# A graph attention layer on 8 cores: order of ScalarE's and VectorE's work in the first stage, GpSimd's last jobs before its first maximum, and 32 extra identity turns on TensorE

### What does this kernel compute?

```python
h = jnp.maximum(_layernorm(x, axis=-1), 0.0)          # x: [4096, 1024] f32
seq = (h @ W_seq).reshape(N, H, DH)                    # 16 heads of 64
score1 = jnp.einsum('nhd,d->hn', seq, a1)
score2 = jnp.einsum('nhd,d->hn', seq, a2)
scores = leaky_relu(score1[:, :, None] + score2[:, None, :], 0.2)
scores = scores + (1.0 - adj)[None, :, :] * MASK_VAL
attn = softmax(scores, axis=-1)
hidden = jnp.einsum('hij,jhd->ihd', attn, seq).reshape(N, D_IN) @ W_out + b_out
return x + elu(hidden)
```

### Which lines change?

In ScalarE's program the root of a group of tiles is issued behind the two `take_hi` of the same item in all cases; those from the eighth group on were ahead of `norm` and `take_hi` before. Tile 2 has its statistics, root and `norm` ahead of tile 1's high and low parts. Tile 1's statistics stand between the split of the weights' slices 4 and 5. GpSimd makes all 16 adjacency pieces, which are loaded in earlier items, before its first maximum, and writes the ones of `seq_y` after it. At items 32, 64 and 96, VectorE copies the finished projection out of PSUM (`take_y`, `take_b`) between its part of the maximum and the difference. The last column scores of the first chunk are taken tile by tile. TensorE turns the identity 32 times into a part of `acc` before tile 0. Two slices of the output weights are split four items later.

```diff
+WARMING = 32
-SPREAD = {0: (2, 3), 1: (4,), 2: (5, 6), 3: (7,), 4: (8, 9)} | {q: (q + 5,) for q in range(5, T - 5)}
+SPREAD = {0: (3,), 1: (4,), 2: (5, 6), 3: (7,), 4: (8, 9)} | {q: (q + 5,) for q in range(5, T - 5)}
-for i in range(2, len(SCALES)):
+for i in range(3, len(SCALES)):
     q = SPREAD_IN[SCALES[i][-1]]
-    ROOTS.setdefault((q, "behind") if i < AT_ONCE else (q + 1, "ahead"), []).append(i)
+    ROOTS.setdefault(q if i < AT_ONCE else q + 1, []).append(i)
-ADJ_AT = tuple(2 + 29 * n // 15 for n in range(ADJ_CHUNKS))
+ADJ_AT = tuple(1 + 25 * n // 15 for n in range(ADJ_CHUNKS))
-W_AT |= {3 * T + n: (4, k) for k, n in enumerate((2, 4, 11, 13, 19, 21, 26, 28))}
+W_AT |= {3 * T + n: (4, k) for k, n in enumerate((6, 8, 11, 14, 19, 22, 26, 29))}
+B0 = [(t, t + 1) for t in range(0, T - 2, 2)] + [(T - 2,), (T - 1,)]
...
-                for n in range(ADJ_CHUNKS - 1):
+                for n in range(ADJ_CHUNKS):
                     make_adj(n)
-                    if n == ADJ_CHUNKS - 3:
-                        pool.wait_ge(xn_made, T)
-                        pool.memset(seq_y[:, :, :, DH:DC], 1.0).then_inc(ones_made, 1)
                 top_of_all(0)
-                make_adj(ADJ_CHUNKS - 1)
+                pool.wait_ge(xn_made, T)
+                pool.memset(seq_y[:, :, :, DH:DC], 1.0).then_inc(ones_made, 1)
...
+                for n in range(WARMING):
+                    pe.transpose(acc[:, 3, n % 4 * P:(n % 4 + 1) * P], ident[:], ident[:])
                 turn(0, 0)
...
                 for k in range(3, K):
                     split_hi(0, k)
-                root(1)
+                    if k == 5:
+                        root(1)
...
                     if q is not None and q < T:
-                        for i in ROOTS.get((q, "ahead"), ()):
-                            root(i)
-                        if 0 < q and q + 2 < T:
+                        if q == 0:
+                            root(2)
+                        if q + 2 < T:
                             norm(q + 2)
                         if q + 1 < T:
                             for p in range(2):
                                 take_hi(q + 1, p)
-                        for i in ROOTS.get((q, "behind"), ()):
+                        for i in ROOTS.get(q, ()):
                             root(i)
-                            if q == 0 and i == 2:
-                                norm(2)
...
-                for k in range(3, K):
+                for k in range(3, 5):
                     split_lo(0, k)
                 spread(1)
+                for k in range(5, K):
+                    split_lo(0, k)
...
                     if n and n % T == 0:
                         tops(n // T - 1)
+                        if q is not None:
+                            take_y(q)
+                            take_b(q)
+                        differences(n // T - 1)
...
                     if q is not None and q < T:
+                        if q == 0:
+                            spread(2)
                         if q + 1 < T:
                             for p in range(2):
                                 take_lo(q + 1, p)
...
+                        if q == T - 1:
+                            take_b0(len(B0) - 2)
                     if q is not None:
-                        if q >= T:
+                        if q >= T and n % T:
                             take_y(q)
                             take_b(q)
```

More of the change, by code:

```diff
@@ L181 @@
 W_AT |= {2 * T + 4 + 2 * k: (3, k) for k in range(K)}
-W_AT |= {3 * T + n: (4, k) for k, n in enumerate((2, 4, 11, 13, 19, 21, 26, 28))}
+W_AT |= {3 * T + n: (4, k) for k, n in enumerate((6, 8, 11, 14, 19, 22, 26, 29))}
 WA_AT = {n + 2: c for n, (c, k) in W_AT.items() if k == K - 1 and c < NP}
 WO_HEADS = (CH[0] - 1, H0[2], H0[2] + 1, H0[2] + 2)
+B0 = [(t, t + 1) for t in range(0, T - 2, 2)] + [(T - 2,), (T - 1,)]
+B0_OF = {t: i for i, group in enumerate(B0) for t in group}
 def head_ended(u):
@@ L739, in compare @@
                     if c == 0:
-                        act.wait_ge(b0_taken, t // 2 + 1)
+                        act.wait_ge(b0_taken, B0_OF[t] + 1)
                     else:
@@ L946, in take_b0 @@
                 def take_b0(i):
-                    ts = slice(2 * i, 2 * i + 2)
-                    dve.wait_ge(y0_taken, 2 * i + 2)
+                    n, ts = len(B0[i]), slice(B0[i][0], B0[i][-1] + 1)
+                    dve.wait_ge(y0_taken, B0[i][-1] + 1)
                     if i:
                         dve.wait_ge(b0_taken, i)
-                    dve.tensor_tensor(b_prod, seq_x[:, :, ts, 0:DH],
-                                      a12[:, 1:2, :].unsqueeze(2).to_broadcast([P, CH[0], 2, DH]), ALU.mult).then_inc(b_prod_made, 1)
+                    dve.tensor_tensor(b_prod[:, :, 0:n], seq_x[:, :, ts, 0:DH],
+                                      a12[:, 1:2, :].unsqueeze(2).to_broadcast([P, CH[0], n, DH]), ALU.mult).then_inc(b_prod_made, 1)
                     dve.wait_ge(b_prod_made, i + 1)
-                    dve.tensor_reduce(bs[:, 0:CH[0], ts], b_prod, AX_X, ALU.add).then_inc(b0_taken, 1)
+                    dve.tensor_reduce(bs[:, 0:CH[0], ts], b_prod[:, :, 0:n], AX_X, ALU.add).then_inc(b0_taken, 1)
                 def take_a(c, t):
@@ L973, in tops @@
                         dve.wait_ge(warmed, 1)
-                        dve.wait_ge(b0_taken, T // 2)
+                        dve.wait_ge(b0_taken, len(B0))
                     else:
@@ L977, in tops, with differences @@
                     dve.tensor_reduce(top[:, hs], bs[:, hs], AX_X, ALU.max).then_inc(top_made, 1)
+                def differences(c):
+                    hs = slice(H0[c], H0[c] + CH[c])
                     dve.wait_ge(top_all_made, c + 1)
@@ L1104, in _ @@
                     if n == T:
-                        take_b0(T // 2 - 1)
+                        take_b0(len(B0) - 1)
                     if n and n % T == 0:
                         tops(n // T - 1)
+                        if q is not None:
+                            take_y(q)
+                            take_b(q)
+                        differences(n // T - 1)
                     elif n > T and n % T == 2:
```

### What does the profiler show before the change?

The page is one execution under the profiler, slowest core; times in us unless marked ns, Lnnn a source line. Parts: engine busy times, 40 slices in busy tenths (PEclk is TensorE's granted clock), DMA queues, the critical chain, the costliest instruction groups (busy, mean ns, idle before and its releaser), DMA issues. The chain is left out here.

```text
span 729.0 us, 18685 instructions; the slowest of 8 cores (726.0 to 729.0 us)
## 1 busy us (share of the span) xinstructions
PE 675.5 (93%) x7684; PEld 585.6 (80%) x7684; DVE 544.0 (75%) x1089; ACT 520.4 (71%) x908; POOL 47.4 (7%) x30
## 2 busy tenths in 40 slices
PE   4788878789899999999999999999899999998997
PEld 2566656567799999999999999999899999688753
DVE  5598778877697797883789776637898695788825
ACT  4445656659698788884696877637989886599714
POOL 0032331233100000000000000000000000000000
PEclk9899999999999999999999999999999999999999
DMA  8876687866433333332434334524465465000002
GB/s 254 284 257 227 226 311 263 198 245 199 133 128 131 109 105 116 103 124 81 131 97 134 117 106 132 170 78 131 146 217 175 133 203 189 17 2 2 1 2 115
DMA packets 29641, 105.56 MB, mean 145 GB/s; under 512 B 3301, under 2 KB 3301, under 8 KB 29302
## 3 DMA queue, kind: packets, MB, share of 16 engines
q1 hardware_dynamic: 29558, 104.38, 44.3%
HBM read 85.46 MB, written 18.91 MB: 143 GB/s over the span
## 5 line engine op out<-in xcount | busy, mean ns | idle before, releaser
L743 ACT ACTIVATE m<-arow,bs 128x512 int8<-128x512 f32 x512 | 321.6, 710 | 17.6 <-PE acc L614 9.9
L614 PE MATMUL acc<-vals,m 128*128 128x130 f16 x4096 | 250.7, 220 | 3.7 <-DVE vals L1031 3.6
L614 PEld LDWEIGHTS acc<-vals,m 128*128 128x128 fp8e4 x4096 | 244.5, 97 | 6.4 <-DVE vals L1031 4.4
L539 PE MATMUL yb<-wy,hT 128*128 128x260 f16 (+1 forms) x512 | 134.9, 263 | 5.9 <-DVE bs L934 5.8
L541 PE MATMUL yb<-wy,hT 128*128 128x260 f16 (+1 forms) x512 | 134.5, 263 | 0.0
L540 PE MATMUL yb<-wy,hT 128*128 128x260 f16 (+1 forms) x512 | 134.3, 262 | 0.0
L539 PE MATMUL yb<-wx,hT 128*128 128x260 f16 (+1 forms) x416 | 119.8, 288 | 13.8 <-DVE hT L899 13.7
L540 PE MATMUL yb<-wx,hT 128*128 128x260 f16 (+1 forms) x416 | 119.6, 288 | 0.0
L541 PE MATMUL yb<-wx,hT 128*128 128x260 f16 (+1 forms) x416 | 119.4, 287 | 0.0
L762 ACT ACTIVATE vals<-prod 128x520 f16<-128x520 f32 x128 | 75.4, 640 | 43.0 <-PE acc L614 21.8
L1031 DVE SCALAR_TENSOR_TENSOR vals<-vals,prod 128x520 f16<-128x520 f16 x128 | 84.3, 700 | 17.1 <-ACT vals L762 17.1
(11 more groups left out here) (143 smaller groups left out, 750.8 us busy)
## 6 DMA issues: line engine op xcount, KB each, us to landing
hT<-hT_by_tile SPq DMA_DIRECT2D x87, 512.0 KB, 3.9
seq_y<-x SPq DMA_DIRECT2D x32, 512.0 KB, 6.7
hT_by_tile<-hT SPq DMA_DIRECT2D x20, 512.0 KB, 3.8
hidT<-adj SPq DMA_DIRECT2D x16, 512.0 KB, 7.3
arow<-a_by_head SPq DMA_DIRECT2D x16, 256.0 KB, 4.5
wst<-w_out SPq DMA_DIRECT2D x8, 512.0 KB, 4.5
hT_by_tile<-prod SPq DMA_DIRECT2D x6, 512.0 KB, 3.8
hT_by_tile<-hid SPq DMA_DIRECT2D x6, 512.0 KB, 3.5
```

The costliest lines, as they stand in the source:

```text
L539: pe.matmul(y, left[:, 0, k, :], hi[:, k, c0:c1], start=k == 0, stop=False)
L614: i = pe.matmul(acc[:, it, m * 2 * DC:(m + 1) * 2 * DC], mask[:, j, it * P:(it + 1) * P], vals[:, u % V_SLOTS, j, m].rearrange("p x d -> p ...
L743: i = act.activation(m1[:, u % M1_SLOTS, j, :].bitcast(I8), arow[:, h % AROW_SLOTS, :], ACT.Sign, bias=bs[:, h, b * BLK + j:b * BLK + j + 1])
```

### How fast was the old version?

| | us |
|---|---|
| median of 3 runs (lowest, highest) | 731.49 (731.43, 732.08) |
| profiled execution, its own time | 731.16 |
| its span, slowest core | 729.0 |
| TensorE busy with matmuls in the span | 675.5 (93%) |
| VectorE busy | 544.0 (75%) |
| ScalarE busy | 520.4 (71%) |
| GpSimd busy | 47.4 (7%) |
| TensorE busy from 60 to 80, of 20.0 | 18.03 (VectorE 16.74, DMA share 0.80) |
| TensorE busy from 80 to 100, of 20.0 | 16.16 (VectorE 15.79, DMA share 0.77) |
| TensorE busy from 380 to 500, of 120.0 | 119.86 (VectorE 83.48, DMA share 0.37) |

### What was expected?

The prediction took TensorE as nearly always busy from about 196 us, leaving gains in the first stage and at chunk seams. Its terms, 10 + 4 + 5 = 19 us, led from 731.5 to 712.5 us, range 704 to 723.

### Did it help?

Run time went down by 1.3%.

The changed kernel takes 721.99 us (median of 4 runs, 721.34 to 723.14), the kernel before 731.46 us in the same comparison (730.64 to 732.08). The ratio is 0.9873, with a 95% interval of 0.9855 to 0.9891. That is 9.5 us, just under half of the 19 us that I had forecast, near the upper edge of my range.

What follows compares the result with a forecast made beforehand.

Steps and rivals of the forecast that it cites:

- the sum: Whole kernel: 10 us in the first stage, 4 us at the start, 5 us at the first seam, together 19 us.
- the gain would reach the end almost in full: Whole kernel: TensorE is nearly always busy from about 196 us, so earlier gains should reach the end almost in full.
- First stage, forecast 10 us after the start: First stage: with the root behind norm and high part, about 10 of TensorE's 18.3 us waiting for low parts go.
- The start, forecast 4 us: Before tile 2: its norm comes some 3 us earlier, TensorE's 4.68 us gap shrinks and may keep the clock; 4 us.
- The seams, forecast 5 us: First seam: copies no longer wait for GpSimd's maximum (three waits, 5.8 us), and the clock at 0.50 after it; 5 us.
- The slower rival: First stage: DMA can't deliver faster, low parts come no earlier, the 32 turns delay tile 0; 734 us, chance of slower 0.04.

### Why the prediction missed half of its gain

**The main cause of the gain.** The change makes the kernel 9.5 us faster (721.99 against 731.46 us), because ScalarE now issues the root of the variance behind the norm and the high part of other tiles. Before, ScalarE idled some 3.4 us ahead of most roots until VectorE had the variance, and TensorE got the low parts late, by 1.40 and 0.50 us in turn. (Each value of a turned tile is split into two f16 numbers, the high and the low part.) With the roots alone put ahead again the changed kernel took 737.41 us, 15.4 us more, and the stretch from the sixth to the last tile of the first stage went back from 117.7 to 131.9 us; before it was 132.0 us. The rest of the change, without the new place of the roots, thus makes the kernel 6 us slower than before. The Trainium skill, page "Perfetto Trace Analysis", section "Tensor Engine Instruction", says that ScalarE, VectorE and GpSimd are strict first-in first-out. By that rule an instruction that waits holds back all behind it, and the trace agrees: in the kernel before, a norm began 0.11 us behind the root ahead of it (94.81 behind 94.70 us), after 3.40 us in which ScalarE ran nothing.

**The main cause of the shortfall: what the sum left out.** I wrote that the gain would reach the end almost in full, and gave the moved splits of the output weights no term at all. This is the step that failed with the largest price. They cost most of what was missing: with them alone put back the kernel took 717.03 us, 5.0 us less. In the last chunk ScalarE does, for one unit of values after another, 8 compares (4.99 us) and the high parts of the values (1.16 us). With the change it has no gap from 492 to 525 us, and three splits of 1.04 us each stand in that stretch; the copies came late, TensorE stood 3.98 us, and the clock fell to 0.57 for 4 us. With the old places the first of these splits ran ahead of the stretch, where ScalarE idles 1.41 us without it, and both the wait and the loss of the clock were gone. The move did shorten one wait for a copy early in the last chunk, from 2.47 to 1.33 us, but it brought the one of 3.98 us and another of 1.72 us. With these splits and the old order at the second and third seam both put back the kernel took 716.14 us.

**First stage, forecast 10 us after the start.** The mechanism was right, the size too small: it gave 14.3 us from the sixth tile on, 12.0 us from the seventh. I had counted one wait for nearly every pair of tiles; the 20 waits are two for nearly every pair (1.40 and 0.50 us). They fell from 18.3 to 7.9 us. I had capped the gain by VectorE's busy share (15.79 of 20.0 us) and by DMA. VectorE rose to 19.45 of 20.0 us busy from 60 to 80 us, and to 16.90 to 19.42 us in the next three stretches of 20 us, so it could do more than I had assumed.

**The start, forecast 4 us.** I had counted on a gap of TensorE ahead of tile 2 and on half clock behind it. The second tile's projection did begin 3.9 us earlier and at full clock (22.57 against 26.45 us). But by the sixth tile 0.1 us of lead was left on the slowest cores, and by the seventh it was 2.4 us (53.98 against 56.36 us). The idle time moved rather than went away: from 20 to 50 us TensorE was busy for 24.2 us before and 24.1 us now. The clock that was kept from 24 to 30 us was lost from 40 to 44 us (0.62 and 0.53, where it was 1.00). ScalarE waited for variances as long as before (12.1 against 12.5 us from 20 to 50 us; 4.21 us at 36.8 us as at 38.5 us before). So the step that failed is the belief that a gap closed on TensorE at 24 us is a gain in full, while ScalarE's roots still wait for VectorE's statistics. VectorE in turn waited 5.5 us for high parts from ScalarE in these 30 us, so no single engine is shown to set the pace. The 32 turns of the identity are worth nothing here: without them the time was 722.04 us. They keep the clock (1.00 from 22 to 24 us, 0.50 without them), and it isn't TensorE's clock that bounds this stretch. Start and first stage together came to 14.4 us against my 14. That is luck: the start gave less and the rest more.

**The seams, forecast 5 us.** A seam is the point where one chunk of heads ends and the next begins; there the maximum over all nodes is taken. I had counted on copies out of PSUM that no longer wait for the maximum, at 5.8 us in three waits, and on a clock kept at the first seam. This step failed: the first seam gave 2.1 us and the other two cost 1.4 us. Only 3.3 of the 5.8 us lay behind a seam at all (2.74 us behind the first, 0.59 us behind the third); the third wait, 2.46 us, lay in the last chunk, 22 us behind the third seam. At the first seam the stretch from the last tile's copy to the difference fell from 5.18 to 3.08 us. GpSimd gave 2.0 us of that: before, on six cores, it began its first maximum as late as 1.4 to 2.7 us after the reduction on VectorE had ended, and 7.1 to 7.9 us after its own last multiplication of adjacency; with the change it began 0.1 us after the reduction. Column scores taken tile by tile gave 0.7 us, and the copies that now stand ahead of the difference cost 0.6 us. TensorE's wait of 2.74 us is gone and its clock stays at 1.00, where it was at 0.50 from 192 to 194 us; yet from the first difference to the second reduction the kernel takes only 0.4 us less. No run puts the order of the copies at the first seam back alone. With the adjacency loads alone put back to later items, the maximum came 9.6 us after its reduction began on the slowest core, and the kernel took 728.88 us, 6.9 us more than with the change. That GpSimd needs its time between the two kinds of work bears on a sentence of the Trainium skill, page "GPSIMD Engine Reference", section "Instruction dispatch": the first call of newly loaded code costs about 6 us more, with no instruction visible in the profile. Here the gap was 5.9 to 8.6 us, and it came at each change between multiplication and maximum, so the trace agrees in size; no run here shows what, if anything, is loaded in it.

At the second and third seam there was nothing to win, as VectorE waits there only 0.5 to 0.6 us for GpSimd's maximum. What I had taken for a copy waiting for the maximum was, once moved ahead, a difference waiting for the projection: at the second seam it came 2.54 us instead of 0.84 us behind the reduction. Putting the old order back at these two seams took 1.7 us off the stretch between the first and second difference, and 0.8 us off the time, which is inside the measurement's uncertainty.

**The account on the slowest cores.** The lead over the kernel before came and went as follows, in us: start and first stage 14.4, first seam +2.1, second and third seam -1.4, last chunk -4.6, behind the last reduction -1.1, together 9.4 us of span. The last 1.1 us is lost behind VectorE's last instruction, which ends at 716.1 us of a span of 719.6 us, against 726.6 of 729.0 us. It is the last store of the output: it lands 3.1 us after its issue, against 2.0 us before. Why it takes longer stays open.

**The slower rival.** I had said that DMA might not deliver x, adjacency and stores faster, so that the low parts come no earlier and the time is 734 us. The changed kernel's DMA share is 0.89 to 1.01 in the four windows of 20 us from 60 to 140 us (0.76 to 0.81 before), and from 60 to 182 us VectorE now waits for loads of x, 1.4 to 6.3 us by core, which it did not before. At one place such a wait of 3.46 us stands ahead of a low part in VectorE's order, and TensorE waits 2.18 us for that low part, the longest wait left in this stage on the slowest core. It is the pattern of the root once more, on another engine. The last tile of the first stage is copied out from 163.0 to 167.5 us, where the cores lay between 181.3 and 182.1 us before. So DMA bounds the slower cores a little, but it didn't turn the result. In the profiled executions a slower pace of the adjacency loads did not help: with them put back to later items the first reduction for a maximum began at 169.0 us on the latest core, against 169.1 us with the change.

### What carries over to other kernels?

- On an engine that works in order, an instruction whose input comes last belongs behind all those whose input is there; look for an engine that idles ahead of a cheap instruction (0.20 us here) with long ones behind it.
- "A waits for B" on one seam doesn't hold for its siblings: list the single waits behind a sum with their times. Before a copy is moved ahead of a difference, look at each seam for whether the copy's own input is ready by then.
- A gain holds to the end only if every later stage keeps its slack: give each line of a diff a term of its own, small moves on the busiest engine too. Here a move of two splits of 1 us by four items, and of three more by one item, cost 5.0 us, a third of what the start and the first stage had gained.

### What did the runs show of the hardware?

GpSimd's idle time between a multiplication of adjacency and a following maximum over partitions was never below 5.9 us where the maximum came as soon as it could: 7.1 to 7.9 us on the six cores of the kernel before where it held the maximum back, and 5.9 to 8.1 us on the eight cores of the changed kernel with the adjacency loads late. From the maximum to the next multiplication it was 7.9 to 8.6 us on the eight cores of the kernel before, while a fill of memory behind the maximum followed at once in the changed kernel (169.81 us behind 169.53 us).
